# Pseudo-inverse: its two linear terms computed by GpSimd, a factor 15 moved into ScalarE's copies

### What does this kernel compute?

```python
def _moore_penrose_pinv(x, num_iters):      # num_iters = 6
    I = jnp.eye(m, dtype=x.dtype)
    V = x
    for _ in range(num_iters):
        KV = x @ V
        V = 0.25 * V @ (13.0 * I - KV @ (15.0 * I - KV @ (7.0 * I - KV)))
    return V

attn2 = softmax(q_l @ k_l.T)                # 64 x 64 for each batch and head
attn2_inv = _moore_penrose_pinv(attn2, 6)
out = attn1 @ (attn2_inv @ (attn3 @ v))
```

### What was edited?

VectorE no longer makes `y7` and `ylin`; GpSimd makes both, each with one subtraction. So that a subtraction is enough, `ylin` now holds (13/15)I - Y, `y2t` holds Y²/15, `qm` therefore Q/15, and ScalarE's last copies scale by 15/4 in place of 1/4. A new semaphore `pi_lin` tells TensorE and VectorE that a pair is ready. In GpSimd's program the first pair of a batch stands between `angles` and `products` of the next batch's tokens, and pairs 1 to 5 stand after `products`. In batch 3 all six stand between the third and the fourth group of gathers.

```diff
+            def linear_terms(b, n):
+                pool.wait_ge(S["pi_act"], PI_ACT * b + (1 if n == 0 else 4 * n))
+                if n:
+                    pool.wait_ge(S["pi_dve"], PI_DVE * b + n)
+                pool.tensor_tensor(y7, eye(id7), ym, ALU.subtract)
+                pool.tensor_tensor(ylin, eye(id13), ym, ALU.subtract).then_inc(S["pi_lin"], 1)
...
             def tokens(b):
...
                 for i in range(2):
                     angles(pool, step, i, rnd)
+                linear_terms(b - 1, 0)
                 products(pool, step, b, waiting)
...
                 for g in range(CH):
+                    if g == 3:
+                        for n in range(ITERS):
+                            linear_terms(NB - 1, n)
                     if g >= 3:
                         pool.wait_ge(S["c_done"], g - 2)
...
             for b in range(1, NB):
                 tokens(b)
+                for n in range(1, ITERS):
+                    linear_terms(b - 1, n)
...
                         elif s == "square":
-                            copy(y2t, 0, 1.0)
+                            copy(y2t, 0, 1 / 15)
...
                         elif k < ITERS - 1:
-                            copy(ym, 0, 0.25)
-                            copy(yt, 1, 0.25)
-                            copy(vt, 2, 0.25)
+                            copy(ym, 0, 15 / 4)
+                            copy(yt, 1, 15 / 4)
+                            copy(vt, 2, 15 / 4)
...
-                        if s == "init" or (s == "next" and k < ITERS - 1):
-                            dve.wait_ge(S["pi_act"], PI_ACT * b + act_n[0] + 1)
-                            dve.scalar_tensor_tensor(out=y7, in0=ym, scalar=-1.0, in1=eye(id7), op0=ALU.mult, op1=ALU.add)
-                            dve.scalar_tensor_tensor(out=ylin, in0=ym, scalar=-15.0, in1=eye(id13), op0=ALU.mult,
-                                                     op1=ALU.add).then_inc(S["pi_dve"], 1)
-                            dve_n[0] += 1
-                        elif s == "poly":
+                        if s == "poly":
                             dve.wait_ge(S["pi_pe"], PI_PE * b + pe[0] + 1)
-                            dve.wait_ge(S["pi_dve"], PI_DVE * b + dve_n[0])
+                            dve.wait_ge(S["pi_lin"], ITERS * b + dve_n[0] + 1)
...
                     elif s == "poly":
                         copied(act_n[0])
-                        pe.wait_ge(S["pi_dve"], PI_DVE * b + dve_n[0])
+                        pe.wait_ge(S["pi_lin"], ITERS * b + lin_n[0])
                         product(1, y2t, y7)
```

More of the change, by code:

```diff
@@ L341, in build @@
             qkl_ps klbd_ready qlbd_ready g_ps g_first g_ready s2_ps s2_sub s2_exp xbd_ready xt_ps xt_sb
-            pi_pe pi_act pi_dve s3m_pe s3m_used m3_ready m3_ps g3_shift
+            pi_pe pi_act pi_dve pi_lin s3m_pe s3m_used m3_ready m3_ps g3_shift
             s3_pe s3_exp pv3_pe c3_sb o3_ps w3_ready z_ps z_ready
@@ L352, in build @@
         PI_ACT = 2 + 4 * (ITERS - 1) + 2
-        PI_DVE = 2 * ITERS
+        PI_DVE = ITERS
         HALF_UNITS = 16 + 1
@@ L675, in step, with eye @@
                     waiting()
+            def eye(t):
+                return t[:, :].rearrange("p (o c) -> p o c", o=1).to_broadcast([P, PAIRS, LM])
+            def linear_terms(b, n):
[4 more added lines that the diff above has]
+                pool.tensor_tensor(ylin, eye(id13), ym, ALU.subtract).then_inc(S["pi_lin"], 1)
             def tokens(b):
@@ L953, in _ @@
                 dve.tensor_scalar(id7[r, :], ident[r, r], 7.0, None, ALU.mult)
-                dve.tensor_scalar(id13[r, :], ident[r, r], 13.0, None, ALU.mult)
+                dve.tensor_scalar(id13[r, :], ident[r, r], 13 / 15, None, ALU.mult)
             dve.tensor_scalar(wq[:, :, 0:D], wq[:, :, 0:D], DH ** -0.5, None, ALU.mult)
@@ L1562, in landmarks @@
             def landmarks(b):
-                act_n, dve_n = [0], [0]
+                act_n, dve_n, lin_n = [0], [0], [0]
                 def text_unit(i, bank):
@@ L1644, in pinv @@
                         act_n[0] += 2
-                        dve_n[0] += 1
+                        lin_n[0] += 1
                     elif s == "square":
```

### What did one profiled run look like?

One profiled execution on the slowest core, in us unless ns is written; L12 is line 12 of the kernel. 1 busy time (PEld: TensorE's weight loads), 2 busy tenths in 40 slices (PEclk: granted clock), 3 DMA queues, 4 the chain that ended last, 5 costly groups with the idle time before them and its releaser, 6 DMA issues.

```text
span 1123.4 us, 23208 instructions
## 1 busy us (share of the span) xinstructions
PE 947.6 (84%) x10044; PEld 512.1 (46%) x10044; DVE 706.2 (63%) x1115; ACT 509.9 (45%) x831; POOL 247.4 (22%) x349
## 2 busy tenths in 40 slices
PE   3568898999787887998778979989999967887998
PEld 1346442345563422345545323456666645532345
DVE  7878634885685348875966378842323396636984
ACT  1034564564335555552345645533333323563553
POOL 6514000000550000003750004603545220001220
PEclk9588998999888989999789989999999999997999
DMA  8000000001200001013030003334666310001342
GB/s 339 6 1 2 2 1 1 38 39 57 87 2 2 2 1 38 39 57 106 2 95 2 1 1 120 143 121 144 216 206 200 139 42 3 3 1 38 116 138 80
DMA packets 27919, 73.89 MB, mean 66 GB/s; under 512 B 5285, under 2 KB 6569, under 8 KB 27690
## 3 DMA queue, kind: packets, MB, share of 16 engines
q1 hardware_dynamic: 19754, 48.29, 11.8%
q0 software_dynamic: 8064, 24.13, 6.8%
HBM read 36.22 MB, written 36.18 MB: 64 GB/s over the span
## 4 chain that ended last, share of the span: by engine, by line
PE 52%; DVE 20%; issue 5%; ACT 4%; DMA 1%; POOL 0%; SPq 0%; DVEq 0%; ACTq 0%
PE ps L1800 7%; PE ps L1633 7%; DVE arena L1168 5%; DVE m3part L1091 4%; PE ps L1903 4%; PE ps L1919 4%; PE ps L1620 3%; PE ps L1780 3%; PE ps L1784 3%; PE ps L1593 2%; PE ps L1731 2%; ACT prob L800 2%; PE ps L1586 2%; PE ps L1763 2%; DVE r_all L1192 2%
## 5 line engine op out<-in xcount | busy, mean ns | idle before, releaser
L1168 DVE TENSOR_REDUCE arena<-ps 128x16 bf16<-128x1024 f32 x132 | 161.0, 1220 | 88.5 <-PE ps L1731 78.4
L1091 DVE TENSOR_REDUCE m3part<-ps 128x2 f32<-128x1024 f32 x128 | 154.3, 1221 | 59.3 <-PE ps L1586 59.2
L842 ACT ACTIVATE prob<-ps 128x512 f32<-128x512 f32 (+1 forms) x288 | 147.8, 560 | 60.5 <-PE ps L1763 54.7
L800 ACT ACTIVATE prob<-ps 128x1024 f32<-128x1024 f32 x128 | 126.6, 1023 | 74.8 <-PE ps L1593 74.6
L1633 PE MATMUL ps<-arena 64*64 64x64 f32 x3840 | 136.7, 228 | 6.5 <-DVE arena L1135 3.1
L1633 PEld LDWEIGHTS ps<-arena 64*64 64x64 f32 x3840 | 125.9, 142 | 29.5 <-issue 12.7
L809 ACT ACTIVATE arena<-ps 128x512 f32<-128x512 f32 x96 | 56.9, 596 | 90.0 <-PE ps L1633 89.0
L464 POOL TENSOR_TENSOR arena<-xb,sb_const 128x512 f32<-128x512 f32 x7 | 7.7, 1097 | 390.9 <-DMA xb<-x 390.7
L902 ACT ACTIVATE prob<-ps 128x512 f32<-128x512 f32 x96 | 52.0, 595 | 81.2 <-PE ps L1903 81.2
L1586 PE MATMUL ps<-coef_t,g 64*128 64x512 bf16 x256 | 52.1, 425 | 41.0 <-DVE m3part L1091 34.9
L855 ACT ACTIVATE out_sb<-ps 128x512 f32<-128x512 f32 x64 | 38.2, 597 | 95.2 <-PE ps L1800 95.2
(11 more groups left out here) (293 smaller groups left out, 1427.9 us busy)
## 6 DMA issues: line engine op xcount, KB each, us to landing
out<-out_sb SPq DMA_DIRECT2D x32, 512.0 KB, 2.7
rows_dram<-o_even SPq DMA_DIRECT2D x12, 512.0 KB, 8.2
y_dram<-prob SPq DMA_DIRECT2D x12, 512.0 KB, 3.3
arena<-out SPq DMA_DIRECT2D x6, 512.0 KB, 5.3
ql_bd<-rows_dram SPq DMA_DIRECT2D x6, 512.0 KB, 5.4
kl_bd<-rows_dram SPq DMA_DIRECT2D x6, 512.0 KB, 5.5
arena<-out SPq DMA_DIRECT2D x8, 256.0 KB, 2.9
out<-arena SPq DMA_DIRECT2D x8, 256.0 KB, 2.0
```

The lines of the kernel that those rows point to most:

```text
L800: act.activation(p3[:, a:a + 2, :].rearrange("p n (e c) -> p e n c", e=2), ps[:, bank:bank + 2, :].rearrange("p e (n c) -> p e n c", n=2), ...
L842: act.activation(p1[:, g, pp, 0:w], ps[:, 2 + pp % 2, 0:w], ACT.Exp).then_inc(S["p1_ready"], 1)
L1091: ins = dve.tensor_reduce(m3part[:, p:p + 2, u % CH], ps[:, bank:bank + 2, :], AX.X, ALU.max)
L1168: dve.tensor_reduce(halves[:, :, MAXROW:MAXROW + 8], ps[:, 0:2, :].rearrange("p a (h c) -> p a h c", c=LM), AX.X, ALU.max).then_inc(S["s1m ...
```

### How long did it take before?

| | |
|---|---|
| time, median of 3 runs | 1118.07 us (1117.2 to 1119.72) |
| the profiled execution's own time | 1126.27 us |
| its span | 1123.4 us |
| TensorE busy | 947.6 us (84%) |
| VectorE busy | 706.2 us (63%) |
| ScalarE busy | 509.9 us (45%) |
| GpSimd busy | 247.4 us (22%) |
| share of the ending chain on TensorE / VectorE / ScalarE / GpSimd | 52% / 20% / 4% / 0% |

### Did it help?

The edit cost 2.7% of the run time.

The changed kernel takes 1148.7 us (median of 4 runs, 1147.79 to 1150.46) against 1117.74 us before, a ratio of 1.0266 with a 95% interval of 1.0234 to 1.0297. It is slower by 31.0 us.

A forecast was written before the change was run, and what follows sets the result against it. The prediction took in-order hand-over between TensorE, ScalarE and VectorE, with VectorE busy on row maxima, as the bound. Delay +29.5, restarts +3 and relief -2 summed to +30.5 us, 1148.6 us, range 1142 to 1154 us.

The forecast's parts named there:

- the delay: Step 1's `poly`, batches 0 to 2: second pair ready 10.9, 9.1 and 9.5 us after `poly` began before, 29.5 us.
- the restarts: After each stop in batches 0 to 2, TensorE may resume at a lower clock: 1 us each, 3 us.
- the relief in batch 3: Batch 3 has no `products` and VectorE loses its pairs where busy: at most 5.5 us, taken as 2 us gained.
- The main cause, the place in GpSimd's program: Batches 0 to 2: all of `products` stands between GpSimd's pairs for steps 0 and 1, so in-order TensorE stops; 29.5 us.
- VectorE's relief: Pseudo-inverse's first steps: 48 VectorE operations fewer would help; only 2 us counted, for batch 3.
- Steps 2 to 5 as equal: Every batch: GpSimd's pair ends about a microsecond later than VectorE's, just inside the time for Y²; no change counted.
- the rival that fell: Follow-ups' rival: GpSimd's longer terms cost in every step, 2.5 us a pair against 1.3; no chance given.
- The strongest way to the other side: TensorE's wait for the second pair largely hidden, only VectorE's relief counts: about 1111 us; faster by over 0.2% had chance 0.03.

### Why was the prediction right?

The prediction was 1148.6 us and the time is 1148.7. The direction and the cause were right. Three of its terms were off: the delay was 24.9 us and not 29.5, what came with the restarts 4.1 and not 3, and the relief in batch 3 1.6 and not 2. By the traces of before and after these give 27.4 us; the other 3.6 of the measured 31.0 us are not placed. So the agreement to the last digit is luck.

**The main cause, the place in GpSimd's program: right, and shown.** The prediction said that in batches 0 to 2 the pair of step 1 (the two linear terms that `poly`, the product of Y² and 7I - Y, and the sum Q need) cannot be made before all of the next batch's token `products` has run on GpSimd, and that TensorE, which runs in order, stops for it. Measured: three waits of 12.6 us of TensorE for GpSimd, 37.7 us in all, with no matmul in them and ScalarE idle but for 0.2 us at the start of each. With the pairs of steps 1 and 2 put back on VectorE in those batches, and nothing else, the waits fell to 0.2 us and the kernel from 1148.7 to 1106.3 us. So having these two pairs behind `products` costs 42 us, and what is left of the change saves 10.5 us against the 1116.8 of before. With the pair of step 1 alone put back, the wait moved to the pair of step 2, 5.2 us long, and the kernel took 1131.0 us. The loss follows what stands behind `products`, not the number of pairs on GpSimd. And with a wait for the end of `products` added to the kernel before, and every pair left on VectorE, the kernel took 1144.7 us: the wait alone is enough.

**The length of the delay: too large.** The prediction put the second pair 10.9, 9.1 and 9.5 us behind the old start of `poly`, 29.5 us. Counted from the start of the pair of step 0, `poly` of step 1 began 22.7 us later in all three batches (78.05 to 100.74, 316.51 to 339.20, 564.94 to 587.65), and 14.0, 14.8 and 14.4 us later before (79.46 to 93.47, 309.85 to 324.64, 546.30 to 560.67). That is 8.7 + 7.9 + 8.3 = 24.9 us. The mis-sized term is the length of `products`: it was taken as in the trace of before, 19.9 us in batch 0 and 18.9 in the others, and it ran in 17.6 us in all three, with VectorE making no pair beside it. Putting pairs back on VectorE made it longer again: 18.3 us with the pair of step 1, 18.9 with those of steps 1 and 2. The Trainium skill, page SBUF — State Buffer, section "Who interferes with whom", says that a VectorE instruction with two SBUF inputs contends with a GpSimd instruction that reads SBUF. This trace agrees, in both directions: besides the longer `products`, VectorE's term took 1.38 us beside the first operations of `products`, which are 128x512, and 0.69 us with GpSimd idle.

**The restart at a lower clock: 1 us each was close here, and is no rule.** From the starts of `poly` to the whole, batches 0 to 2 lost 29.0 us (37.9 more from the first Q to the last, 8.9 less ahead of it), which leaves 4.1 us for the restarts and what hangs on them, where 3 were put; this is a remainder, and 3.8 us of it lie behind the start of `poly` of step 1. The granted clock was 0.50 for 4 us behind the hole. Shorter holes were dearer for their length: the kernel before with only a wait of 5 us added in three batches lost 27.9 us for 15.4 us of waiting, and 8.4 of those could not be placed. The changed kernel with only the pair of step 1 put back lost 24.7 us, against the one without any wait, for 15.6 us of waiting. Why short holes cost more is not shown.

**VectorE's relief: it lay where the prediction counted none.** The prediction took 2 us for it, as batch 3 has no `products`, and counted no gain in batches 0 to 2. Batch 3 was 1.6 us shorter, but this is not shown to be the change: the same program took from 66.1 to 69.8 us there in four traces, the shorter the higher the granted clock. In batches 0 to 2 the time from the softmax to the first Q fell from 14.2, 15.0 and 15.0 us to 12.0, 11.3 and 12.0, and with the pairs of steps 1 and 2 put back on VectorE this stays: 10.3 us of the kernel's time hang on the pair of step 0 alone (1116.6 us with it on VectorE, 1106.3 with it on GpSimd). The granted clock in `poly` of step 0 of batch 0 was 0.50 with the pair on VectorE and 1.00 with it on GpSimd, and how much of the gain hangs on that is not separated. In the changed kernel the gain is real and invisible: TensorE arrives earlier at a wait whose end is set by GpSimd.

**Steps 2 to 5 as equal: right on balance.** A pair takes 2.5 us on GpSimd and 1.3 on VectorE, yet with 15 of the 24 pairs on GpSimd (those of steps 3 to 5, and all of batch 3) the kernel took 1116.6 us against 1116.8 (ratio 0.9979 to 1.001). The Trainium skill, page GPSIMD Engine Reference, section "Elementwise — side-by-side cycle accounting", puts an operation with two inputs at about twice VectorE's time. The trace agrees, with 1.27 against 0.69 us for 128x512. That each slower term costs time is the rival that fell: in step 2 of batch 0 GpSimd's pair ended at 108.67 us, and the copy of Y², which `poly` needs too, at 109.83.

**The strongest way to the other side**, 1111 us if the wait had been hidden: with the pairs of steps 1 and 2 back on VectorE, and so without the wait, the kernel took 1106.3 us. The relief was there, and larger than that sum had it, but the wait was not hidden.

### What carries over to other kernels?

An engine that is 22% busy is not free at the moment that counts: before moving an operation to it, lay its program order beside the time at which the operand is ready and the time at which the result is needed, above all around its long uninterrupted stretches. An operation that takes twice as long on the other engine costs nothing if another input of its consumer comes later still. When a change is slower, ask whether one part of it still gains: here putting back 6 of 24 pairs turned +31 us into -10.5 us.

### What did the runs show of the hardware that was not expected?

The same `products` on GpSimd took longer the more pairs VectorE made beside it. In batches 0, 1 and 2 it took 17.6, 17.6 and 17.7 us with none of pairs 0 to 2 on VectorE, 18.3 in all three with one, 18.9, 18.9 and 18.9 with two, and 19.8, 19.8 and 19.0 with all three; in the last of these the third pair began only 0.2 us before `products` ended. A pair of VectorE's thus lengthened GpSimd's work by up to 0.9 us, and was itself slowed to up to twice its time.

With no change in the program, about 7 us of a 1117 us kernel go with TensorE's mean granted clock: over the 13 runs of before, the four with a mean of 0.952 or more had spans of 1112.5 to 1113.2 us, the four with 0.936 or less 1116.1 to 1119.7. The five between do not follow it strictly (1114.9 us at 0.938, 1116.7 at 0.949), so the clock is not all of it. A single pair of traces can be wrong by that much, as the pair of before and after was.
